# Norm roots by logarithm and exponential on ScalarE, skip term and modulation copy on ScalarE, both SiLUs adjacent, one xs buffer, and new places for the small steps

**Profiler page.** The page is one execution under the profiler, slowest core; times in us unless marked ns, Lnnn a source line. Parts: engine busy times, 40 slices in busy tenths (PEclk is TensorE's granted clock), DMA queues, the critical chain, the costliest instruction groups (busy, mean ns, idle before and its releaser), DMA issues. The chain is left out here.

```text
span 1897.8 us, 24295 instructions
## 1 busy us (share of the span) xinstructions
PE 1559.8 (82%) x6298; PEld 982.2 (52%) x6299; DVE 1340.9 (71%) x2211; ACT 906.3 (48%) x1590; POOL 1156.0 (61%) x774
## 2 busy tenths in 40 slices
PE   4576879888889788888888888864299999999997
PEld 2132434434344244343443333442299999999996
DVE  3599999899899899899989989941333333333332
ACT  2565575575565656647556556422033333333332
POOL 1465676686876866867767678743245455555543
PEclk9687899898889899888988989887599999999998
DMA  3400500500500500320240050051462222323222
GB/s 114 190 0 3 210 0 21 203 17 6 223 14 9 203 31 6 145 89 11 90 145 11 6 211 17 6 203 41 139 174 55 54 53 55 56 52 57 52 58 34
DMA packets 62782, 145.41 MB, mean 77 GB/s; under 512 B 11526, under 2 KB 43680, under 8 KB 54392
## 3 DMA queue, kind: packets, MB, share of 16 engines
q1 hardware_dynamic: 42600, 108.20, 15.4%
q0 software_dynamic: 20112, 36.46, 9.0%
HBM read 121.85 MB, written 23.84 MB: 77 GB/s over the span
## 5 line engine op out<-in xcount | busy, mean ns | idle before, releaser
L518 POOL TENSOR_TENSOR bx<-u,wide 128x1024 f32<-128x1024 f32 x256 | 600.8, 2355 | 234.4 <-DVE ss L1072 233.0
L1072 DVE TENSOR_TENSOR_SCAN ss<-ss,bx 128x512 f32<-128x512 f32 x512 | 624.8, 1220 | 39.6 <-ACT ss L691 27.8
L856 PE MATMUL ysum<-hc,ident 128*128 128x512 f32 x1024 | 548.7, 669 | 115.9 <-DVE hc L1080 73.6
L691 ACT ACTIVATE ss<-dt,zero_bias,a_neg 128x512 f32<-128x512 f32 x512 | 394.6, 778 | 370.4 <-DVE hc L1080 369.5
L856 PEld LDWEIGHTS ysum<-hc,ident 128*128 128x128 f32 x1024 | 202.2, 213 | 401.8 <-issue 205.8
L1080 DVE TENSOR_TENSOR hc<-ss,wide 128x512 f32<-128x512 f32 x512 | 350.2, 684 | 12.1 <-PE ysum L856 2.4
L1323 ACT ACTIVATE hidden<-up,b 128x128 f32<-128x128 f32 x568 | 177.8, 364 | 373.4 <-PE up L1349 373.4
L1292 POOL DMA_INDIRECT out<-result,tokens x71 | 147.9, 2083 | 204.8 <-DVE result L1413 200.0
L1349 PEld LDWEIGHTS up<-rows_t,w 128*128 128x128 f32 x2272 | 266.3, 193 | 4.7 <-DVE tokens L1390 1.1
L1349 PE MATMUL up<-rows_t,w 128*128 128x128 f32 x2272 | 266.7, 276 | 0.7 <-DVE tokens L1390 0.7
L1363 PE MATMUL down<-w_all,hidden 128*128 x1136 | 256.9, 379 | 0.0
(11 more groups left out here) (153 smaller groups left out, 1504.0 us busy)
## 6 DMA issues: line engine op xcount, KB each, us to landing
wide<-bc SPq DMA_DIRECT2D x64, 1024.0 KB, 6.8
rows<-region POOLq DMA_DIRECT2D x71, 129.0 KB, 3.4
wide<-in_w SPq DMA_DIRECT2D x8, 1024.0 KB, 12.7
w_all<-in_w SPq DMA_DIRECT2D x8, 1024.0 KB, 6.3
f<-in_x SPq DMA_DIRECT2D x8, 512.0 KB, 8.5
x<-in_x SPq DMA_DIRECT2D x8, 512.0 KB, 3.4
mod_row<-mod_rows SPq DMA_DIRECT2D x8, 512.0 KB, 4.2
out<-x SPq DMA_DIRECT2D x8, 512.0 KB, 9.3
```

The lines of the kernel that those rows point to most:

```text
L518: nc.gpsimd.tensor_tensor(bx[:, q % NBX, :, :], u[:, j, :].unsqueeze(1).to_broadcast([P, 2, L]), b_bc[:, st:st + 2, :], ALU.mult).then_inc ...
L691: nc.scalar.activation(ss[k % NSS][:, :], dt[:, j, :], ACT.Exp, scale=a_neg[:, j, st:st + 1], bias=zero_bias[:, 0:1]).then_inc(exp_done, 1)
L856: nc.tensor.matmul(ysum[:, :], ident[:, :], hc[:, k % NHC, :], start=(st == 0), stop=(st == DS - 1)).then_inc(y_summed, 1)
L1072: nc.vector.tensor_tensor_scan(bank, bank, bx[:, (k // 2) % NBX, k % 2, :], 0.0, ALU.mult, ALU.add).then_inc(scan_done, 1)
```

**Old kernel.**

| | before |
| --- | --- |
| time, median of 3 | 1899.84 us |
| the profiled execution, its time / its span | 1899.72 us / 1897.8 us |
| busy share of the span: TensorE / VectorE / ScalarE / GpSimd | 82% / 71% / 48% / 61% |
| busy in 460 to 910 us (450 us of steady scanning): VectorE / ScalarE / GpSimd | 417.9 / 267.6 / 326.0 us |
| end of the scans of the last sequence | about 1251 us |
| first expert tile starts on TensorE | 1369 us |

**Computes.**

```python
h = _layernorm(x) * (1 + ca) + sa                    # norm "x", eps 1e-5
xz = einsum('bld,ed->ble', h, in_proj_w); xs, z = split(xz, 2)
xs = silu(causal_conv4(xs) + conv_b)
x_dbl = einsum('bld,ed->ble', xs, x_proj_w)          # dt_r, Bm, Cm
dt = softplus(einsum('blr,dr->bld', dt_r, dt_proj_w) + dt_proj_b)
# for every position: state = exp(dt * A) * state + dt * Bm * xs;  y = sum over 16 states of state * Cm
y = (ys + D * xs) * silu(z)
h1 = _ln(einsum('bld,ed->ble', y, out_proj_w) + h)   # norm "1", eps 1e-12
f = leaky(h1 @ ffn_w1.T + ffn_b1) @ ffn_w2.T + ffn_b2
x = x + ga * _ln(f + h1)                             # norm "2", eps 1e-12
h = _layernorm(x) * (1 + cb) + sb                    # norm "3", eps 1e-5; then gate, top 2, experts
```

**Patch.**

- Each of the four norms took the root of its variance on GpSimd (add eps, power of -0.5, product with the negated mean). Now ScalarE computes it as Ln, Exp with scale -0.5, and a negated copy, and GpSimd keeps only the product with the mean.
- The skip term D * xs is computed by ScalarE into yg, and VectorE's read of the state sum becomes a plain addition.
- The copy of the sequence's modulation columns moves from VectorE to ScalarE.
- silu_z moves from place 30 to place 51, directly ahead of silu_x of the next sequence.
- xs has one buffer where it had two, so the first convolution tap of a sequence waits for the previous sequence's readers.
- Nearly all small steps have new places.
- The new code can also give some products with C to GpSimd; the tuples of ON_POOL that would name them are empty, so it issues nothing, and it is left out below.

```diff
@@ -26,6 +26,8 @@
...
+NHP = 1
+ON_POOL = ((), (), (), ())
...
@@ -131,7 +163,7 @@
 
         h_t = sb("h_t", [P, FT, L])
         h_res = sb("h_res", [P, FT, L])
-        xs = sb("xs", [P, 2, JT, L])
+        xs = sb("xs", [P, JT, L])
         zs = sb("zs", [P, JT, L])
         x_dbl = sb("x_dbl", [DTR + 2 * DS, L])
         dt = sb("dt", [P, JT, L])
@@ -151,13 +184,14 @@
         mod_row = sb("mod_row", [P, 4, DM])
         x1 = sb("x1", [P, TT, DM])
         h3 = sb("h3", [P, TT, RW])
-        minus_half = sb("minus_half", [P, TT])
-        stats, mv, away, var, rstd, shift = ({} for _ in range(6))
+        eps_out = sb("eps_out", [P, 1])
+        eps_in = sb("eps_in", [P, 1])
+        stats, mv, log_var, rstd, less, shift = ({} for _ in range(6))
         for which in NORMS:
             stats[which] = sb(f"stats_{which}", [P, TT, 6])
             mv[which] = sb(f"mv_{which}", [P, TT, 2])
-            away[which] = sb(f"away_{which}", [P, TT])
-            var[which] = sb(f"var_{which}", [P, TT])
+            log_var[which] = sb(f"log_var_{which}", [P, TT])
+            less[which] = sb(f"less_{which}", [P, TT])
             rstd[which] = sb(f"rstd_{which}", [P, TT])
             shift[which] = sb(f"shift_{which}", [P, TT])
         logits = sb("logits", [P, TT, NE])
@@ -432,34 +473,17 @@
                     last = nc.gpsimd.tensor_copy(pad_rows[:, k, DM:RW].bitcast(U32), pad_no.bitcast(U32))
                 last.then_inc(pool_set, 1)
 
-            def rsqrt(which, eps):
-
-                def widen(s):
-                    wait_apart(pool, mean_ready[which], s + 1, pool_set)
-                    nc.gpsimd.tensor_scalar(away[which][:, :], mv[which][:, :, 0], -1.0, None, ALU.mult)
-                    nc.gpsimd.tensor_scalar(var[which][:, :], mv[which][:, :, 1], eps, None,
-                                            ALU.add).then_inc(var_ready[which], 1)
-
-                def root(s):
-                    pool.wait_ge(var_ready[which], s + 1)
-                    nc.gpsimd.tensor_tensor(rstd[which][:, :], var[which][:, :], minus_half[:, :],
-                                            ALU.pow).then_inc(root_ready[which], 1)
-
-                def offset(s):
-                    wait_apart(pool, root_ready[which], s + 1, pool_set)
-                    nc.gpsimd.tensor_tensor(shift[which][:, :], away[which][:, :], rstd[which][:, :],
+            def offset(which):
+                def step(s):
+                    wait_apart(pool, less_ready[which], s + 1, pool_set)
+                    nc.gpsimd.tensor_tensor(shift[which][:, :], mv[which][:, :, 0], less[which][:, :],
                                             ALU.mult).then_inc(shift_ready[which], 1)
-
-                def step(s):
-                    widen(s)
-                    root(s)
-                    offset(s)
                 return step
 
             def times_dt(j):
                 def step(s):
                     pool.wait_ge(dt_ready, s * JT + j + 1)
-                    nc.gpsimd.tensor_tensor(u[:, j, :], dt[:, j, :], xs[:, s % 2, j, :], ALU.mult).then_inc(u_ready, 1)
+                    nc.gpsimd.tensor_tensor(u[:, j, :], dt[:, j, :], xs[:, j, :], ALU.mult).then_inc(u_ready, 1)
                 return step
 
             def gate_y(j):
@@ -517,13 +541,22 @@
...
             program(pool, prelude,
-                    front={26: [rsqrt("x", LN_EPS_OUT)], 63: [times_dt(0), times_dt(1)]},
-                    gates={22: [times_dt(2)], 36: [times_dt(3), gate_y(0)], 55: [gate_y(1)], 58: [gate_y(2)]},
-                    back={2: [gate_y(3)], 23: [rsqrt("1", LN_EPS_IN)], 40: [shift_x], 55: [rsqrt("2", LN_EPS_IN)], 57: [scale_n2, residual],
-                          60: [rsqrt("3", LN_EPS_OUT)], 62: [scale_n3], 63: [shift_n3]},
-                    tail={12: [scatter(0)], 23: [scatter(1)], 33: [scatter(2)], 49: [scatter(3)]},
+                    front={28: [offset("x")], 63: [times_dt(0), times_dt(1)]},
+                    gates={14: [times_dt(2)], 28: [times_dt(3)], 58: [gate_y(0), gate_y(1)], 63: [gate_y(2)]},
+                    back={7: [gate_y(3)], 20: [offset("1")], 48: [shift_x], 50: [offset("2")], 53: [scale_n2, residual], 61: [offset("3")],
+                          63: [scale_n3, shift_n3]},
+                    tail={32: [scatter(0)], 35: [scatter(1)], 37: [scatter(2)], 39: [scatter(3)]},
                     scan=products)
             pool.wait_ge(scattered, 16 * 2 * TT * B)
...
@@ -544,6 +577,11 @@
                                      bias=zero_bias[:, 0:1]).then_inc(a_ready, 1)
                 act.wait_ge(a_ready, 3)
 
+            def next_modulation(s):
+                act.wait_ge(mod_copied, 2)
+                nc.scalar.activation(mod_now[:, :], mod_col[:, :, s], ACT.Identity,
+                                     bias=zero_bias[:, 0:1]).then_inc(mod_copied, 1)
+
             def hidden(f):
                 def step(s):
                     if f == 0:
@@ -558,16 +596,16 @@
             def tap(j):
                 def step(s):
                     if j == 0:
-                        wait(act, u_ready, JT * (s - 1))
-                        wait(act, y_read, JT * (s - 1))
+                        wait(act, u_ready, JT * s)
+                        wait(act, xproj_full, s)
                     wait_apart(act, xin_full, JT * s + j + 1, consts_set)
-                    nc.scalar.activation(xs[:, s % 2, j, :], fp[j % 2][:, :], ACT.Identity,
+                    nc.scalar.activation(xs[:, j, :], fp[j % 2][:, :], ACT.Identity,
                                          scale=conv_w[:, j, DC - 1:DC], bias=conv_b[:, j:j + 1]).then_inc(tap_last, 1)
                 return step
 
             def silu_x(s):
                 wait_apart(act, conv_done, JT * (s + 1), consts_set)
-                nc.scalar.activation(xs[:, s % 2, :, :], xs[:, s % 2, :, :], ACT.Silu).then_inc(xs_ready, 1)
+                nc.scalar.activation(xs[:, :, :], xs[:, :, :], ACT.Silu).then_inc(xs_ready, 1)
                 nc.scalar.preload_act_table_set("natural_log_exp_and_others")
 
             def silu_z(s):
@@ -575,6 +613,14 @@
                 nc.scalar.activation(zs[:, :, :], zs[:, :, :], ACT.Silu).then_inc(z_ready, 1)
                 if isinstance(s, int) and s == B - 1:
                     nc.scalar.preload_act_table_set("natural_log_exp_and_others")
+
+            def skip(j):
+                def step(s):
+                    if j == 0:
+                        wait(act, out_full, 2 * s)
+                    nc.scalar.activation(yg[:, j, :], xs[:, j, :], ACT.Identity, scale=d_skip[:, j:j + 1],
+                                         bias=zero_bias[:, 0:1]).then_inc(skip_ready, 1)
+                return step
 
             def copy_z(j):
                 def step(s):
@@ -654,6 +700,19 @@
 
             def half(q):
                 return bp[q // 2][:, (q % 2) * DM:(q % 2 + 1) * DM]
+
+            def root(which, eps):
+                def step(s):
+                    act.wait_ge(mean_ready[which], s + 1)
+                    nc.scalar.activation(log_var[which][:, :], mv[which][:, :, 1], ACT.Ln,
+                                         bias=eps[:, 0:1]).then_inc(log_var_ready[which], 1)
+                    act.wait_ge(log_var_ready[which], s + 1)
+                    nc.scalar.activation(rstd[which][:, :], log_var[which][:, :], ACT.Exp, scale=-0.5,
+                                         bias=zero_bias[:, 0:1]).then_inc(root_ready[which], 1)
+                    act.wait_ge(root_ready[which], s + 1)
+                    nc.scalar.activation(less[which][:, :], rstd[which][:, :], ACT.Identity, scale=-1.0,
+                                         bias=zero_bias[:, 0:1]).then_inc(less_ready[which], 1)
+                return step
 
             def normalize(which, src, dst, ready):
 
@@ -687,19 +746,25 @@
...
             program(act, prelude,
-                    front={24: [nx[0]], 25: [nx[1]], 26: [nx[2]], 27: [nx[3]], 29: [hidden(0), hidden(1)], 32: [tap(0)], 37: [tap(1)], 42: [tap(2)],
-                           47: [tap(3)], 51: [silu_x], 56: [copy_xdbl], 58: [dt_abs(0), dt_relu(0), dt_exp(0)], 59: [dt_log(0)],
-                           60: [dt_abs(1), dt_relu(1)], 61: [dt_exp(1), dt_log(1)]},
-                    gates={3: [dt_abs(2)], 4: [dt_relu(2), dt_exp(2), dt_log(2)], 5: [dt_abs(3)], 8: [dt_relu(3)], 10: [dt_exp(3)], 11: [dt_log(3)],
-                           15: [copy_z(0)], 22: [copy_z(1)], 23: [copy_res(0), copy_res(1)], 25: [copy_z(2)], 26: [copy_z(3)], 30: [silu_z]},
-                    back={23: [n1[0], n1[1], n1[2], n1[3]], 28: [hidden2(0), hidden2(1)], 32: [copy_f1(0)], 34: [copy_f1(1)], 37: [copy_f1(2)],
-                          40: [copy_f1(3)], 52: [n2[0]], 53: [n2[1]], 54: [n2[2], n2[3]], 59: [n3[0], n3[1], n3[2], n3[3]]},
-                    tail={4: [copy_h3(0), copy_h3(1)]},
+                    front={12: [next_modulation], 26: [root("x", eps_out)], 27: [nx[0], nx[1], nx[2], nx[3]], 34: [hidden(0), hidden(1)],
```

(129 more changed lines are left out.)

19 lines of the change are left out of this document (10 added, 9 removed).

**Forecast.** The prediction took VectorE to bound the scans and summed 14.6 (modulation copy) + 1.5 (state sum read) + 9 (shorter waits) + 2 (norms after the last scan) = 27 us, so 1873 us, range 1855 to 1889 us.

**Effect.** Run time went down by 1.7%.

The changed kernel takes 1866.8 us (median of 4 runs, 1864.5 to 1871.9) where the kernel before takes 1899.8 us: 33.0 us less, a ratio of 0.983 with a 95% interval of 0.9809 to 0.9851. The profiled execution took 1871.9 us (span 1870.3 us), the longest of the four.

The account below looks back on a forecast made before the run.

Parts of the forecast that it names:

- Step 1: While sequences are scanned, VectorE sets the pace: busy 417.9 of 450 us, about 152 us a sequence; ScalarE and GpSimd have slack.
- Step 2: Modulation copy of 2084 ns leaves VectorE and counts in full: 14.6 us in seven overlapped sequences.
- Step 3: VectorE's read of the state sum falls from 725 to 679 ns, 32 times: 1.5 us.
- Step 4: Shorter waits recover a quarter to a third of VectorE's 32 us idle: about 1.3 us a sequence, 9 us in seven.
- Step 5: After the last scan three norm chains run bare; 0.7 us saved in each makes 2 us.
- The slower case: New places and single xs buffer delay GpSimd or ScalarE at sequence borders: 4 us more idle each, about 1905 us; chance 0.06.

**Why the time was right and most of its reasons were not.**

**What made the kernel faster.** The main cause is the new places of the small steps: the kernel before with its old operations at the new places took 1877.4 us instead of 1899.8, 22.5 of the 33 us. The roots as Ln and Exp on ScalarE give another 9.0 us: with the power put back the kernel took 1875.8 us instead of 1866.8. The skip term, the modulation copy and the single xs buffer together gave about 1.5 us, within the scatter. The 9.0 us hold at the new places; the roots were not moved at the old ones.

**Step 1, VectorE sets the pace of the scans: right, but too simple.** All of the profiled gain lies in the scans (four sequences took 611.7 us before and 590.5 after). But VectorE is only the engine that works most in a ring: it waits for ScalarE's exponentials, those queue behind small steps that wait for GpSimd or TensorE, and these wait for VectorE again. Time taken off VectorE counts only where no other member of the ring holds the next step.

**Step 2, the modulation copy is worth 14.6 us: wrong.** This was more than half of the forecast sum. It took 2.08 us in each sequence and lay on the busiest engine of the scans with no idle time before it, so it was counted in full. Moved to ScalarE alone, it made the kernel 4.5 us slower (1904.4 us); put back on VectorE at another place in the changed kernel, it took 0.245 us and changed nothing (1866.3 us). The copy did not work for 2.08 us: it ended with GpSimd's running product, at 555.31 and 555.29 us. And ScalarE's next norm waited for GpSimd's steps behind the same product anyway: it began 6.66 us behind the start of GpSimd's two products, with the copy or without it. Busy time of 2 us was in truth a wait shared with another engine.

**Step 3, VectorE's read of the state sum falls from 725 to 679 ns: right in size.** It measured 673 ns, 1.7 us in 32 of them. Its share in the time was too small to be told apart.

**Step 4, shorter waits give 9 us: right in kind, undersized, and worked out wrongly.** The forecast took a quarter to a third of 32 us idle as recovered, and called that 1.3 us a sequence. But the 32 us lie in 450 us, about three sequences of 152 us, so that share is 2.7 to 3.6 us a sequence, 19 to 25 us in seven. By its own words the sum would have been 37 to 43 us and the time 1857 to 1863 us. VectorE's idle time fell by 8.6 us in four sequences, a fifth of its 43.6 us; at this rate it is 15 us in seven. The roots alone gave 9.0 us: with the power back on GpSimd, ScalarE waited 22.2 us at the norms in 450 us of scanning, and 6.7 us with Ln and Exp in its own queue. ScalarE's load did rise, by 11.9 us in four sequences (361.3 to 373.2 us); a skip product took 801 ns, where the forecast had at most 707. The two table loads that fell away were taken as part of the 9 us; moving silu_z alone in the kernel before, which saves them, gave 2.2 us (ratio 0.9988, 0.9978 to 0.9997).

**The omitted term is the places.** They were read as a risk at the border of sequences and never as a gain, and they are the largest term of all.

**The grouping of the SiLUs.** The Trainium skill, ScalarE: Activation LUTs, "Table sets: the hidden batching unit", says that functions of one set should be run together before a switch and that one set holds both ln and exp. The trace agrees on the loads: four of 1283 ns in a sequence before, two after. With silu_z put back to its early place in the changed kernel there were six, and it took 1876.3 us; the gain of grouping alone on the kernel before was the 2.2 us.

**Step 5, 2 us less after the last scan: the chain of a norm did get shorter, the stretch did not.** From the start of norm 2 to that of norm 3 in the part after the scans it was 10.87 us before and 10.05 us after, 0.8 us less, close to the 0.7 us of the forecast. Yet from the start of the last scan to the end it was 648.2 us before and 651.6 us after. In the profiled execution of the changed kernel, TensorE's granted clock was 0.50, the lower level, in a part of the feed-forward products there, and one of them took 3.78 us instead of 1.99; with the modulation copy on VectorE again the changed kernel had the upper level there and took 646.2 us. But the old operations at the new places, with the power still on GpSimd, took 646.7 us, so the whole stretch shows no gain of the roots. One execution against another differs by more than the term.

**The slower case, small steps that collide at the borders of sequences, 4 us more idle in each and about 1905 us: it did not come, but a collision is real.** At the three edges between rounds of the loop the first scan waits 2.5 to 2.6 us in the changed kernel and waited 2.5 to 2.7 us before, and ScalarE does not wait before the convolution taps in the four whole sequences, where the single xs buffer could have held it up. But with the places of the output projection, norms and feed-forward changed alone the kernel before took 1932.3 us, with one wait of 8.46 us on ScalarE and one of 5.41 us on VectorE behind it in the fifth sequence, both near unit 38 of 64 and not at the border. With the places of the steps that prepare the next sequence and gate the current one changed alone it took 1899.8 us, no gain. All places together give 22.5 us. The traces suggest how the two halves fit: with the latter places alone the fifth sequence is ahead of the kernel before by 2.1 us at unit 54, and loses it again where ScalarE waits 4.52 us before the third norm; with all places this wait is 0.80 us. No run changes these waits one at a time.

**So the forecast of 1873 us came near by luck, through cancellation.** A copy term of 14.6 us that was worth nothing stood in for a placement term of 22.5 us that was left out. The shares of single places within the 22.5 us stay open, since they do not add up. The new places of the routing steps are even a loss: with them undone the changed kernel took 1861.4 us, although VectorE's products of slots and picks then stretch again from 182 to 758 ns in the mean. VectorE was then 4.3 us more busy in four sequences and 7.0 us less idle.

**What to carry to other kernels.**

Where engines run in-order queues in a ring, price a removed instruction by what the others still wait for: look for the next wait of every other engine behind the same point, and if one ends at the same event, expect little from the removal. A tiny instruction with a long duration can be a wait in disguise; see whether it ends with another engine's instruction before counting it as work. Judge a new table of places as a whole, since of one that saved 22.5 us here, one half alone saved nothing and another cost 33 us.

**What the runs showed of the hardware.**

A VectorE copy of 128x4 took 2.08 us beside a running GpSimd product and 0.245 us at a free moment; a pair of VectorE products with both inputs in SBUF took 1.67 us (from 520.14 us) and 0.28 us when free. The Trainium skill, SBUF — State Buffer, "Who interferes with whom", states that VectorE instructions with two SBUF inputs, and copies in a two-port mode, share a port pair with GpSimd, and that the later one is blocked until the first has finished. The end times of the trace agree with it: 555.31 us for the copy and 555.29 us for GpSimd's product, 521.81 and 521.66 us for the pair. In which mode the copy ran, no trace here shows.

The sequences four to seven are scanned in the rounds of a rolled loop (`Fori` in the kernel). Between two rounds VectorE stood 2.5 to 2.7 us before the first scan, in the kernel before and in the changed one; where the loop is entered and left it stood 0.95 and 0.91 us. With the modulation copy moved to ScalarE alone the three waits between rounds were 3.5 to 3.7 us. SyncE's issue of two loads took 2.01 us instead of about 1 at two of these edges and 0.79 us at the third, so it does not explain them. That all engines meet at this edge is inferred from these times; it was not tested.

Where silu_z ran early in the changed kernel, the table loaded for the Exp behind it did not serve the Ln that followed: six loads of 1283 ns a sequence. Two remain where silu_z and silu_x are adjacent and the load behind them names the set for both functions.
